# Moving two of the second node stage's four products into the attention stage, with shorter waits in the prologue and in the node stages

**Trace summary.** One profiled execution on the slowest core, in us unless ns is written; L12 is line 12 of the kernel. 1 busy time (PEld: TensorE's weight loads), 2 busy tenths in 40 slices (PEclk: granted clock), 3 DMA queues, 4 the chain that ended last, 5 costly groups with the idle time before them and its releaser, 6 DMA issues. The chain is left out here.

```text
span 9993.2 us, 189373 instructions
## 1 busy us (share of the span) xinstructions
PE 6912.5 (69%) x44818; PEld 5997.1 (60%) x44818; DVE 4904.5 (49%) x10362; ACT 3479.4 (35%) x12075; POOL 7374.4 (74%) x6766
## 2 busy tenths in 40 slices
PE   5645555555543699999998688888887555555554
PEld 3544444444443388888886488888886455555554
DVE  4444444444443633333334677777777433333333
ACT  3222222222221244444443255555554233333333
POOL 4588888888887577777775577777775677777776
PEclk5777777777776799999999899898998777777776
DMA  6344444444444754444444466666665432222232
GB/s 193 45 53 55 53 55 53 55 53 53 55 53 56 247 136 132 133 131 134 131 134 130 149 183 186 184 186 186 184 186 171 134 81 80 80 80 80 80 81 76
DMA packets 1011624, 1131.13 MB, mean 113 GB/s; under 512 B 308234, under 2 KB 749261, under 8 KB 1011217
## 3 DMA queue, kind: packets, MB, share of 16 engines
q0 software_dynamic: 426496, 584.88, 30.1%
q1 hardware_dynamic: 585016, 544.97, 18.0%
HBM read 814.19 MB, written 321.46 MB: 114 GB/s over the span
## 5 line engine op out<-in xcount | busy, mean ns | idle before, releaser
L505 POOL DMA_INDIRECT acc<-edge_sums,edge_ix x1568 | 2419.1, 1543 | 610.2 <-issue 286.5
L914 POOL DMA_INDIRECT edge_rows<-kv,edge_ix x1568 | 1497.6, 955 | 498.9 <-issue 449.9
L914 POOL DMA_INDIRECT edge_rows<-types,edge_ix x1568 | 1489.7, 950 | 491.5 <-issue 470.5
L914 POOL DMA_INDIRECT edge_rows<-a,edge_ix x1568 | 1479.8, 944 | 495.3 <-issue 462.7
L559 PE MATMUL edge_sum_psum<-edge_weighted,edge_equal 128*128 128x128 f32 x3136 | 515.4, 317 | 1333.8 <-ACT edge_weighted L575 1333.8
L559 PEld LDWEIGHTS edge_sum_psum<-edge_weighted,edge_equal 128*128 128x128 f32 x3136 | 468.8, 229 | 1349.2 <-issue 1349.2
L1058 DVE TENSOR_TENSOR edge_spread<-edge_rel,edge_place_psum 128x512 f32<-128x512 bf16 x784 | 503.9, 684 | 1211.3 <-PE edge_msg_psum L1002 1198.6
L1311 PE MATMUL edge_q_psum<-rows_tab,edge_spread 128*128 x6272 | 878.9, 300 | 87.1 <-DVE edge_spread L1413 43.8
L548 PE MATMUL edge_row_psum<-edge_tab,edge_spread 128*128 x6272 | 932.5, 310 | 0.0
L548 PEld LDWEIGHTS edge_row_psum<-edge_tab,edge_spread 128*128 128x128 f32 x6272 | 854.6, 219 | 109.3 <-issue 109.3
L1131 PE MATMUL edge_in_psum<-keep_ident,edge_rows 128*128 128x128 f32 x1568 | 332.9, 349 | 836.1 <-DMA edge_rows<-types,edge_ix 834.1
(11 more groups left out here) (201 smaller groups left out, 13731.9 us busy)
## 6 DMA issues: line engine op xcount, KB each, us to landing
edge_rel<-rel SPq DMA_DIRECT2D x196, 512.0 KB
hot<-edge_hot SPq DMA_DIRECT2D x392, 256.0 KB
edge_hot<-hot SPq DMA_DIRECT2D x392, 256.0 KB
edge_rel<-rel SPq DMA_DIRECT2D x392, 128.0 KB
edge_far<-far SPq DMA_DIRECT2D x98, 512.0 KB
acc<-edge_sums,edge_ix POOLq DMA_INDIRECT x1568
node_in<-acc SPq DMA_DIRECT2D x56, 448.0 KB
edge_rows<-a,edge_ix POOLq DMA_INDIRECT x1568
```

The lines of the kernel that those rows point to most:

```text
L505: pool.indirect_dma_start(out=t[f"acc{e % ACCS}"][:, :], out_offset=bass.IndirectOffsetOnAxis(ap=ix[:, h, e:e + 1], axis=0), in_=sums[:, h ...
L914: pool.indirect_dma_start(out=self.rows[:, h, e, :], out_offset=None, in_=table[:, :], in_offset=bass.IndirectOffsetOnAxis(ap=self.ix[:, h ...
```

**Old kernel.**

- time, median of 3 runs: 10002.0 us (9998.36 to 10008.36)
- the profiled execution: 9995.02 us, span 9993.2 us
- POOL busy: 7374.4 us (74%)
- PE busy: 6912.5 us (69%)
- DVE busy: 4904.5 us (49%)
- ACT busy: 3479.4 us (35%)
- granted clock of TensorE, mean: 0.821

**Task.**

```python
edge_index = jnp.stack([src, dst])                  # 12500 nodes x 128, 200000 edges, f32
x = _layernorm(x + segment_sum(w * (x @ W0.T + b0)[dst], src))       # roles as in the call
x = _layernorm(x + layer1(x, ...))       # relu messages, summed at dst; relu update; + x @ W_res
# layer 2, attention over the edges that end in a node, 4 heads of 32
q, k, v = x @ Wq + bq, x @ Wk + bk, x @ Wv + bv
scores = einsum("ehc,ehc->eh", q[col], k[row]) / sqrt(32)
out = segment_softmax(scores, col) applied to v[row], summed at col
x = _layernorm(x + out + x @ Wr + br)
x = _layernorm(x + layer3(x, ...))       # 4 relation types, segment maximum
```

**Change tried.** Node stage 2 multiplies by the weights of k and v alone, and leaves the normalized x, turned, in `tab`. The attention stage begins with 25 batches that multiply `tab` by the own part's weight (result stored to DRAM) and by q's weight (result put back into `tab`); the two clears of `acc` move from DVE to ACT. In node stages 2 and 3 DVE's bias additions are split and put between the other pieces of its step, and ACT's order changes. In the prologue ACT reads the positions of seven blocks in one call. In `edges_sum0` the first five batches use two PSUM banks, and the others lie in the second group of edges alone, five per quad.

```diff
-def starts_of_block(nc, of, b):
+def starts_of_step(nc, of, n):
...
-    return nc.values_load_multi_w_load_instructions(of[0:1, b, :], engines=[mybir.EngineType.Activation], min_val=0, max_val=NP - P, skip_runtime_bounds_check_because=why)[1]
+    return nc.values_load_multi_w_load_instructions(of[0:1, n * STEP:(n + 1) * STEP, :].rearrange("o b i -> o (b i)"), engines=[mybir.EngineType.Activation], min_val=0, max_val=NP - P, skip_runtime_bounds_check_because=why)[1]
...
                 act.wait_ge(starts_made, made(n))
+                starts_of = starts_of_step(nc, starts_at, n)
                 for b in range(n * STEP, (n + 1) * STEP):
-                    full, empty = starts_of_block(nc, starts_at, b)
+                    full, empty = starts_of[2 * (b % STEP):2 * (b % STEP) + 2]
...
-        BATCHES, BATCHES_FIRST, BATCHES_PER_QUAD = -(-NB // QUAD), 5, 3
+        BATCHES, BATCHES_FIRST, BATCHES_PER_QUAD = -(-NB // QUAD), 5, 5
...
+        def batch_bank(i):
+
+            return sum_ps[1] if i < BATCHES_FIRST and i % 2 else tab_ps
...
-            if not isinstance(n, int) or n > 1:
+            if not isinstance(n, int) or n != 1:
                 return range(0)
-            lo = BATCHES_FIRST + BATCHES_PER_QUAD * (QUADS * n + j)
+            lo = BATCHES_FIRST + BATCHES_PER_QUAD * j
...
-                if i >= 1:
-                    pe.wait_ge(tab_made, 1 + i)
+                if i >= 2:
+                    pe.wait_ge(tab_made, i if i < BATCHES_FIRST else 1 + i)
...
-    cat = {1: 4 * D, 2: 4 * D, 3: 4 * D, 4: 0}[layer]
-    own = {1: 2 * D, 2: 2 * D, 3: None, 4: None}[layer]
-    stores = {1: [(t["a1"], 0, D)], 2: [(t["own2"], 2 * D, D)], 3: [], 4: []}[layer]
+    cat = {1: 4 * D, 2: 2 * D, 3: 4 * D, 4: 0}[layer]
+    own = {1: 2 * D, 2: None, 3: None, 4: None}[layer]
+    stores = {1: [(t["a1"], 0, D)], 2: [], 3: [], 4: []}[layer]
...
-                    pe.matmul(slot_of(n, b)[:, :], xT[:, h, b * P:(b + 1) * P], w[:, :], start=True, stop=True).then_inc(mm_made, 1)
+                    turned = tab[:, n * STEP + b, :] if layer == 2 else xT[:, h, b * P:(b + 1) * P]
+                    pe.matmul(slot_of(n, b)[:, 0:cat], turned, w[:, :], start=True, stop=True).then_inc(mm_made, 1)
...
-            in_steps(act, [(root, 2), (copy_turned, 1), (scaled, 2)] if cat else [(root, 2), (scaled, 1)])
+            in_steps(act, [(root, 2), (copy_turned, 1), (scaled, 2)] if layer == 1 else [(copy_turned, 1), (root, 2), (scaled, 2)] if cat else [(root, 2), (scaled, 1)])
...
-            in_steps(v, [(moments, 2)] + ([(add_bias, 0), (shifts, 2)] if cat else [(shifts, 1)]))
+            if layer == 1:
+                in_steps(v, [(sums, 2), (statistics, 2), (moments, 2), (add_bias(0, STEP), 0), (shifts, 2)])
+            elif cat:
+                in_steps(v, [(add_bias(0, 2), 0), (sums, 2), (add_bias(2, 4), 0), (statistics, 2), (add_bias(4, 6), 0), (moments, 2), (add_bias(6, STEP), 0), (shifts, 2)])
+            else:
+                in_steps(v, [(sums, 2), (statistics, 2), (moments, 2), (shifts, 1)])
...
+            def store_own(n, h, k, j):
+                if not (isinstance(n, int) and n == 0 and j == 0):
+                    return
+                load_ix(1, 1, 0)
+                for i in range(BATCHES):
+                    sp.wait_ge(own_copied, made(i))
+                    sp.dma_start(own_rows(i), val[:, i % 2, 0:len(batch_blocks(i)) * D].rearrange("p (b f) -> p b f", f=D)).then_inc(own_out[i % 2], 16)
...
         @block.tensor
         def _(pe):
             pe.wait_ge(consts_in, 16 * 2)
+
+            pe.wait_ge(weights_in, 16 * 4)
+            pe.wait_ge(own_w_made, 1)
+            for i in range(BATCHES):
+                if i >= 2:
+                    pe.wait_ge(own_copied, free(i))
+                for c, b in enumerate(batch_blocks(i)):
+                    mm = pe.matmul(own_ps[i % 2][:, c * D:(c + 1) * D], tab[:, b, :], own_w, start=True, stop=True)
+                mm.then_inc(own_made, 1)
+                if i >= 2:
+                    pe.wait_ge(tab_made, free(i))
+                for c, b in enumerate(batch_blocks(i)):
+                    mm = pe.matmul(q_ps[i % 2][:, c * D:(c + 1) * D], tab[:, b, :], tab[:, NB, :], start=True, stop=True)
+                mm.then_inc(own_q_made, 1)
+            pe.wait_ge(tab_made, BATCHES)
+            pe.wait_ge(own_copied, BATCHES)
...
         @block.scalar
         def _(act):
+            act.wait_ge(nil_made, 1)
+            for i in range(2):
+                act.copy(acc[:, i, :], nil[:, :].broadcast_to([P, WIDE])).then_inc(cleared, 1)
             act.wait_ge(cleared, 3)
...
-            v.memset(acc[:, 0, :], 0.0).then_inc(cleared, 1)
-            v.memset(acc[:, 1, :], 0.0).then_inc(cleared, 1)
-            v.wait_ge(cleared, 3)
+            v.memset(nil[:, :], 0.0).then_inc(nil_made, 1)
+            v.wait_ge(weights_in, 16 * 4)
+            v.tensor_tensor(own_w, own_w, keep.ident[:, :], ALU.add).then_inc(own_w_made, 1)
+            for i in range(BATCHES):
+                blocks = len(batch_blocks(i))
+                v.wait_ge(own_made, made(i))
+                if i >= 2:
+                    v.wait_ge(own_out[i % 2], 16 * (i // 2))
+                v.tensor_tensor(val[:, i % 2, 0:blocks * D].rearrange("p (b f) -> p b f", f=D), own_ps[i % 2][:, 0:blocks * D].rearrange("p (b f) -> p b f", f=D), own_bias.unsqueeze(1).broadcast_to([P, blocks, D]), ALU.add).then_inc(own_copied, 1)
+                v.wait_ge(own_q_made, made(i))
+                v.tensor_tensor(tab[:, i * QUAD:i * QUAD + blocks, :], q_ps[i % 2][:, 0:blocks * D].rearrange("p (b f) -> p b f", f=D), q_bias[:, :].unsqueeze(1).broadcast_to([P, blocks, D]), ALU.add).then_inc(tab_made, 1)
             v.wait_ge(consts_in, 16 * 2)
+            v.wait_ge(own_q_made, BATCHES)
+            for i in range(2):
+                v.wait_ge(own_out[i], 16 * -(-(BATCHES - i) // 2))
```

More of the change, by code:

```diff
@@ L518, in multiply @@
             def multiply(i):
-                if i >= 1:
-                    pe.wait_ge(tab_made, 1 + i)
+                if i >= 2:
+                    pe.wait_ge(tab_made, i if i < BATCHES_FIRST else 1 + i)
                 for c, b in enumerate(batch_blocks(i)):
-                    mm = pe.matmul(tab_ps[:, c * D:(c + 1) * D], xTr[:, b * P:(b + 1) * P], w0[:, :], start=True, stop=True)
+                    mm = pe.matmul(batch_bank(i)[:, c * D:(c + 1) * D], xTr[:, b * P:(b + 1) * P], w0[:, :], start=True, stop=True)
                 mm.then_inc(tab_multiplied, 1)
@@ L595, in add_bias @@
                 blocks = len(batch_blocks(i))
-                v.tensor_tensor(tab[:, i * QUAD:i * QUAD + blocks, :], tab_ps[:, 0:blocks * D].rearrange("p (b f) -> p b f", f=D), b0[:, :].unsqueeze(1).broadcast_to([P, blocks, D]), ALU.add).then_inc(tab_made, 1)
+                v.tensor_tensor(tab[:, i * QUAD:i * QUAD + blocks, :], batch_bank(i)[:, 0:blocks * D].rearrange("p (b f) -> p b f", f=D), b0[:, :].unsqueeze(1).broadcast_to([P, blocks, D]), ALU.add).then_inc(tab_made, 1)
             for i in range(BATCHES_FIRST):
@@ L659, in node_phase @@
     ins = {1: [(t["acc0"], 0), (t["acc1"], 0), (t["acc2"], 0), (t["acc3"], 0)], 2: [(t["ranked1"], D), (t["ranked1"], 2 * D)], 3: [(t["own2"], 0)], 4: []}[layer]
-    cat = {1: 4 * D, 2: 4 * D, 3: 4 * D, 4: 0}[layer]
-    own = {1: 2 * D, 2: 2 * D, 3: None, 4: None}[layer]
-    stores = {1: [(t["a1"], 0, D)], 2: [(t["own2"], 2 * D, D)], 3: [], 4: []}[layer]
+    cat = {1: 4 * D, 2: 2 * D, 3: 4 * D, 4: 0}[layer]
+    own = {1: 2 * D, 2: None, 3: None, 4: None}[layer]
+    stores = {1: [(t["a1"], 0, D)], 2: [], 3: [], 4: []}[layer]
     to, col, wide, index = {1: (t["ranked1"], D, 3 * D, keep.newid), 2: (t["kv"], 0, 2 * D, keep.oldid), 3: (t["types"], 0, 4 * D, keep.oldid), 4: (out, 0, D, keep.oldid)}[layer]
-    kept = {1: cat, 2: 3 * D, 3: cat, 4: 0}[layer]
     with ExitStack() as ctx:
@@ L679, in node_phase @@
             w, bias = m.sb("w", [P, cat]), m.sb("bias", [P, cat])
-            xT = m.sb("xT", [P, 2, STEP * P])
-            res_out = m.sb("out", [P, 2, STEP, kept])
+            if layer != 2:
+                xT = m.sb("xT", [P, 2, STEP * P])
+            res_out = m.sb("out", [P, 2, STEP, cat])
             slots = {1: 6, 2: 2, 3: 4}[layer]
@@ L690, in node_phase @@
             agg_ps = [m.ps(f"agg{i}", [P, 1024]) for i in range(agg_bufs)]
-        weights_in, own_added, shift_made = m.sem("weights_in"), m.sem("own_added"), m.sem("shift_made")
+        weights_in, own_added, shift_made, stats_made = m.sem("weights_in"), m.sem("own_added"), m.sem("shift_made"), m.sem("stats_made")
         in_landed = [m.sem("in_landed0"), m.sem("in_landed1")]
@@ L796, in copy_turned @@
                 act.wait_ge(tr_made, made(n))
-                if n >= 2:
+                if n >= 2 and layer != 2:
                     act.wait_ge(mm_made, STEP * free(n))
@@ L800, in copy_turned @@
                         act.wait_ge(out_landed[h], landed_before(k, 1))
```

(53 more changed lines are left out.)

**Forecast.** Stages run one behind another, so their changes add, with attention bound by POOL: 36 - 50 - 15 - 25 - 5 = -59 us gives 9943 us, stated as 9945, range 9908 to 9982.

**Effect.** The edit hardly moved the run time (-0.39%).

The changed kernel takes 9966.31 us (median of 6 runs, 9960.16 to 9973.39) against 10006.69 us for the kernel before, measured beside it (median of 6): a ratio of 0.9961, 95% interval 0.9948 to 0.9974. It is 40 us faster, inside the forecast range; the forecast gain was 59 us.

What follows compares the result with a forecast made beforehand.

Steps and rivals of the forecast that it cites:

- Attention ends 36 us later: Attention: 25 new batches delay DVE's first spread about 36 us; POOL, at most 32 gathers ahead, stops, so attention ends later.
- Node stage 2 gains 50 us: Node stage 2, 213 us long: halved products, narrower additions and interleaved pieces bring steps near POOL's pace, 50 us less.
- Node stage 3 gains 15 us from waits alone: Node stage 3, 190 us long: work stays the same and only waits go, 15 us less.
- The prologue gives back 25 us by one register load for seven blocks: Prologue: DVE waited 55.9 us for PE behind ACT's copies and register loads; seven blocks' registers in one call give 25 us.
- The batches in the first edge stage give 5 us: First edge stage: the batches only change places, and the second PSUM bank saves about 5 us.
- PE at the low clock through all the batches: Attention's new batches take about 105 us on POOL's path, total about 10025 us; slower was given 0.05.

**Why the prediction was right or wrong.**

The forecast was 9945 us with a range of 9908 to 9982; 9966 was measured, so way and range were right, and the gain, 59 us forecast, came out a third smaller, at 40. The main cause of the gain is the new order of DVE's and ACT's pieces in node stages 2 and 3: with the old order put back and everything else kept, the kernel takes 9995 us, ratio 0.9998 (0.9988 to 1.0007) to the kernel before. With the move in place, the order shortens node stage 2 by 17 us and node stage 3 by 22. The move that names the change costs time on balance: it saves 16 us in node stage 2 and lengthens attention's gathers by 30 to 36. With it undone and all else kept the kernel takes 9934 us, 0.9941 of the kernel before (0.9924 to 0.9958) instead of 0.9961 (0.9948 to 0.9974); with the own part alone put back it takes 9921 us, 0.9930 (0.9913 to 0.9946), clear of the changed kernel.

- *Attention ends 36 us later.* Right in its mechanism, and closer in its number than the mechanism alone would give. The gathers span 36.4 us more, 2017.7 us against 1981.3. The forecast was that 25 batches push back DVE's first spread and that POOL, with two groups of gathers out, stands still for it. In the trace POOL stands once, for 38.06 us against 7.32, which is 31 of the 36 us; the rest is mostly gathers that run 3 ns longer each in this trace, median 949 against 946 ns, 1568 times. With the old order of the pieces and the same attention the gathers span 30.6 us more than before. With the own part put back into the node stage and q left in front of attention the stop is 9.08 us, because the 25 batches then take 24 us, as long as the two clears of `acc` on DVE that they replaced (5642.74 to 5666.56 us). So the own part carries nearly the whole loss.
- *Node stage 2 gains 50 us.* Right in sum: its scatters span 43.2 us less and begin 6.5 us sooner. The forecast put halved products, narrower additions and the new order in one term; the runs divide it. From first to last scatter the stage lasts 182.7 us before, 155.5 with the new order alone, 156.8 with the move alone, 139.5 with both. It lasts 138.3 with three weights left in it: taking the own part out gave nothing, only taking q out did. With the own part gone DVE had 13.5 us less to do, but TensorE's granted clock over these steps was 0.84 instead of 0.99 and DVE waited longer for PE and ACT.
- *Node stage 3 gains 15 us from waits alone.* Right way, too small: 21.7 us in the span of its scatters and 3.0 ahead of them. DVE's work stayed, 126.86 and 127.97 us.
- *The prologue gives back 25 us by one register load for seven blocks.* This is the step that failed. It gave 7 us: the last store of the loop is issued at 249.04 us instead of 255.80, and at 250.71 to 255.27 us in the traces of the three other kernels with the same prologue, so even the 7 are at the upper end. Of the waits from which the term was taken, DVE's wait for PE in one place shrank by 29 us and grew by 32 in the next; POOL's wait for DVE didn't shrink (45.5 us against 40.8). Between two steps ACT now stands for up to 10.4 us, and the load of 14 registers takes up to 8.95 of them, while the loop's copies into the four sums move data. With these copies moved behind the loop the 14 loads take 33 us in all instead of 63, and the loop's last block is copied 27 us sooner (220.77 against 247.96 us), so the loads, stretched by the copies beside them, are the cause. The 25 us were a sum of waits, which says what stood, not what can be had.
- *The batches in the first edge stage give 5 us.* Right. The first scatter comes 39.7 us sooner, at 289.2 us, and then POOL waits 30.97 us for the second group, which starts at 349.61 us instead of 363.53. Of these 13.9 us the prologue has 6.8, so the batches gave 7; no run parts the second PSUM bank, to which the forecast gave the 5 us, from their new place. A first operation that comes sooner isn't a stage that ends sooner.
- *Left over.* The gathers of `edges_sum1`, whose code is the same, span 9.9 us more in the changed kernel's trace (1971.0 against 1961.1) and 1966 to 1967 us in the four other kernels. That is 10 of the 24 us by which this pair of traces falls short of the forecast gain. About half of it is longer waits for index loads (35.9 us against 30.7, and 32 to 35 in three of the others), and half is the 3 ns by which each gather is longer (median 947 ns, in all five other kernels 944). As only this one trace has the longer gathers, they say nothing of the change; the cause of either half stays open.

The way in which it could have become slower, PE at the low clock through all the batches, did not happen: after 23.42 us without work PE's first group of eight records took 2.04 us, and from the fifth group on a group took 1.06, with a granted clock of 0.91 of full speed (2.4 GHz) over the stage.

**What to carry to other kernels.**

Before work is moved out of a stage, lay its pieces between each other: the order alone brought node stage 2 from 182.7 to 155.5 us without touching another stage, and with that done and q gone the own part's product cost nothing where it was. Work put in front of a stage that a running engine feeds is free only up to what that engine can do ahead; here that was 32 gathers of 1.25 us, q's 24 us of batches fitted in the place of the two clears, and the own part's 28 us more did not. Less work did not make node stage 2 shorter by itself (138.3 us with the own part, 139.5 without), so look at the granted clock of the stretch as well. And when a wait is priced, look for what will stand there once it is gone.

**What the runs showed of the hardware that had not been expected.**

One instruction that reads 14 registers from SBUF took between 1.21 and 8.95 us. Behind the last of the loop's copies, where the DMA engines were busy for 2% of the time or less, one load took 1.21 us (at 226.3 us) and was over before PE had finished the block; the next took 3.02 us (at 237.4 us) and ended 1.5 us after PE had. With the copies moved behind the loop the loads took 1.2 and 3.0 us in turn after the first; why there are two lengths is not shown. With the copies in the loop one load took 1.26 us, but five took 6.9 us or more. The Trainium skill, in "Runtime: NRT & Kernel Launch", section "Instruction fetch mechanics", gives register loads about 200 ns per register even in bulk, for loads that the runtime puts in; by it 14 registers would cost an estimated 2.8 us. This case is near that without the copies, and up to about three times as long beside them.

In node stage 2 TensorE was granted a lower clock when it was given fewer weights. With pieces laid between each other the granted clock over the steps was 0.99 of full speed with four weights and with three, and 0.84 with two (a mean over its two levels, 1.2 and 2.4 GHz); with the old order it was 0.87 with four weights (5446 to 5630 us of the kernel before) and 0.79 with two. PE was busy for 100.89 us with three weights and for 96.60 us with two, so the third cost PE little time.
